# Two half turns of the keys, scores in own banks, and a new order of a slot's work in the front block

### What does this kernel compute?

```python
def reference(x, ...):
    h = tok(x, emb_2, emb_3, emb_4)           # hashed 2-, 3-, 4-grams: three gathers, summed, / 4
    h = h + attn(_layernorm(h), ...)          # front block
    h = h + ffn(_layernorm(h), ..., edge_index)   # 262144 edges plus 16384 loops, then experts
    h = h + head_attention(_layernorm(h), ...)
    return h + depth_mlp(_layernorm(h), ...)

# attn, for x of 64 x 256 x 64 and K = 32 phases
key_phase   = tanh(tanh(x @ kw1.T + kb1) @ kw2.T + kb2) * PI
query_phase = tanh(tanh(x @ qw1.T + qb1) @ qw2.T + qb2) * PI
value = x @ vw.T + vb
mem_real, mem_imag = cumsum(cos(key_phase) * value), cumsum(sin(key_phase) * value)
retrieved = sum_k(mem_real * cos(query_phase) + mem_imag * sin(query_phase))
out = retrieved / sqrt(positions * K)
```

### Which lines change?

The turned keys get two banks instead of four; every turn of the keys is done in two halves, and VectorE releases the second when the first has been used. The scores get two banks of their own, `val` two buffers. TensorE's order in a step becomes: transposes, scores of the slot ahead, first projection, transposes of the slot two ahead, second projection and value, node table, output of the slot ahead, embedding. ScalarE's order follows. The second normalisation moves from VectorE to ScalarE as scale and bias, with the bias (`shift`) from VectorE. The roots stand at a step's end. The value bias comes from three bf16 rows that sum to it exactly, against ones in bf16, instead of an f32 matmul; the helper is `exact_rows`, below. VectorE's parts of a step stand at 0, 0.9 and 3.2 stages after it begins, instead of 0, 1.6 and 3.2.

```diff
@@ -265,18 +265,21 @@
         x0, x1 = sb("x0", [P, 2, SB, D]), sb("x1", [P, ST, D])
         xt = sb("xt", [P, T])
         hid, u, phi = sb("hid", [P, 2, T]), sb("u", [P, 2, T]), sb("phi", [P, 2, T])
-        val, sm = sb("val", [P, 2, SB, D]), sb("sm", [P, SB, 384])
+        val, sm = sb("val", [P, 2, 2, SB, D]), sb("sm", [P, SB, 384])
+        v_bias, ones = sb("vbias", [P, D], BF16), sb("ones", [P, P], BF16)
+        vb_part, vb_rest, vb_kept = (sb("vb" + n, [P, D]) for n in ("part", "rest", "kept"))
+        shift = sb("shift", [P, TILES])
...
-        turned = ps("turned", [P, COLS])
-        p_a, p_b, p_c, p_d = (ps("p" + n, [P, 512]) for n in "abcd")
+        turned = ps("turned", [P, COLS // 2])
+        p_a, p_b, p_c, p_d, p_e, p_f = (ps("p" + n, [P, 512]) for n in "abcdef")
...
         p_hid, p_ph = (p[:].rearrange("p (kq t) -> p kq t", kq=2) for p in (p_b, p_c))
-        p_sc = (p_b, p_c)
+        p_sc = (p_e, p_f)
         p_v, p_o = p_d[:, 0:T], p_d[:, T:]
         out_p = p_o.rearrange("p (t d) -> p t d", d=D)
...
@@ -380,15 +383,11 @@
             evict(0)
             squares(0, 0)
+            root(0, 0)
+            one_set()
             act.wait_ge(s_weights, 16)
             for s in range(STEPS):
                 before, last = s - 1, s - 2
-                if is_slot(s):
-                    root(s, 0)
-                if is_slot(last):
-                    root(last, 1)
-                if s < STEPS - 1:
-                    one_set()
                 if is_slot(before):
                     act.wait_ge(s_fold, before + 1)
@@ -396,9 +395,27 @@
                 if is_slot(s):
                     act.wait_ge(s_xt_p, s + 1)
                     a.activation(xt[:], p_xt, ACT.Copy).then_inc(s_xt, 1)
+                    act.wait_ge(s_hid_p, s * 2 + 2)
+                    for kq in range(2):
+                        a.activation(hid[:, kq], p_hid[:, kq], ACT.Tanh, bias=W("q_b1" if kq else "k_b1")).then_inc(s_hid, 1)
+                if is_slot(last):
+                    act.wait_ge(s_shift, last + 1)
+                    for t in range(ST):
+                        col = slice(last * ST + t, last * ST + t + 1)
+                        ins = a.activation(x1[:, t], h[:, last * ST + t], ACT.Identity, scale=std[:, 1, col], bias=shift[:, col])
+                    ins.then_inc(s_x1, 1)
+                if is_slot(s):
+                    act.wait_ge(s_ph, s * 2 + 2)
+                    act.wait_ge(s_phi, s)
+                    for kq in range(2):
+                        a.activation(u[:, kq], p_ph[:, kq], ACT.Tanh, bias=W("q_b2" if kq else "k_b2")).then_inc(s_u, 1)
                 if is_slot(last):
                     act.wait_ge(s_x1_p, last + 1)
                     a.activation(xts[:, last * 2:last * 2 + 2], p_x1.rearrange("p (t n) -> p t n", t=2), ACT.Copy).then_inc(s_x1t, 1)
+                if is_slot(s):
+                    act.wait_ge(s_v, s + 1)
+                    a.activation(val[:, s % 2].rearrange("p two b d -> p (two b d)"), p_v, ACT.Copy).then_inc(s_val, 1)
+                if is_slot(last):
                     act.wait_ge(s_tab_p, last + 1)
                     a.activation(tab[:, slot(last)], p_tab.rearrange("p (t r) -> p t r", r=ROW), ACT.Copy).then_inc(s_tab, 1)
                 if is_slot(before):
@@ -408,21 +425,17 @@
                         if t == ST - 1:
                             ins.then_inc(s_res, 1)
                     act.wait_ge(s_res, before + 1)
-                if is_slot(s):
-                    act.wait_ge(s_hid_p, s * 2 + 2)
-                    for kq in range(2):
-                        a.activation(hid[:, kq], p_hid[:, kq], ACT.Tanh, bias=W("q_b1" if kq else "k_b1")).then_inc(s_hid, 1)
-                    act.wait_ge(s_v, s + 1)
-                    a.activation(val[:].rearrange("p two b d -> p (two b d)"), p_v, ACT.Copy).then_inc(s_val, 1)
-                    act.wait_ge(s_ph, s * 2 + 2)
-                    for kq in range(2):
-                        a.activation(u[:, kq], p_ph[:, kq], ACT.Tanh, bias=W("q_b2" if kq else "k_b2")).then_inc(s_u, 1)
                 if is_slot(s + 1):
                     evict(s + 1)
                 if is_slot(before):
                     squares(before, 1)
                 if is_slot(s + 1):
                     squares(s + 1, 0)
+                    root(s + 1, 0)
+                if is_slot(before):
+                    root(before, 1)
+                if s < SLOTS:
+                    one_set()
         @block.vector
         def _(dve):
@@ -475,17 +488,26 @@
                 for n, name in enumerate(("att_src", "att_dst")):
                     ch.step(v.tensor_tensor(wide[:], gat, repeat(W(name), 2), ALU.mult)); ch.settle()
                     ch.step(v.tensor_reduce(wx[:, :, 16 + 4 * n:20 + 4 * n], wide[:].rearrange("p two (h e) -> p two h e", e=EXPERTS), AX.X, ALU.add)); ch.settle()
+                ch.step(v.memset(ones[:], 1.0))
+                def do(ins):
+                    ch.step(ins)
+                    ch.settle()
+                exact_rows(do, v, v_bias[:], W("v_b"), vb_part[:], vb_rest[:], vb_kept[:], C)
                 dve.sem_inc(s_wx, 1)
             def normed(s, ln):
                 dve.wait_ge((s_std0, s_std1)[ln], s + 1)
                 ch.step(v.reciprocal(std[:, ln, slot(s)], std[:, ln, slot(s)])); ch.settle()
+                if ln == 1:
+                    v.tensor_tensor(shift[:, slot(s)], away[:, 1, slot(s)], std[:, 1, slot(s)], ALU.mult).then_inc(s_shift, 1)
+                    return
                 for t in range(ST):
                     col = slice(s * ST + t, s * ST + t + 1)
-                    to = x1[:, t] if ln else x0[:, t % 2, t // 2]
-                    ins = v.tensor_scalar(to, h[:, s * ST + t], away[:, ln, col], std[:, ln, col], ALU.add, ALU.mult)
-                ins.then_inc((s_x0, s_x1)[ln], 1)
+                    ins = v.tensor_scalar(x0[:, t % 2, t // 2], h[:, s * ST + t], away[:, 0, col], std[:, 0, col], ALU.add, ALU.mult)
+                ins.then_inc(s_x0, 1)
             def split(j):
@@ -504,7 +526,7 @@
                 if part == 0 and is_slot(s - 1):
                     dve.wait_ge(s_u, (s - 1) * 2 + 2)
                     v.scalar_tensor_tensor(out=u[:], in0=u[:], scalar=C("fold"), in1=u[:], op0=ALU.mult, op1=ALU.max).then_inc(s_fold, 1)
-                if part == 2 and s == 0:
+                if part == 0 and s == 0:
                     score_weights()
                 if part == 1:
                     if is_slot(s):
@@ -523,61 +545,60 @@
                 while at[0] < STEPS * 3:
                     s, part = divmod(at[0], 3)
-                    if step_time(s) + part * 1.6 > stages:
+                    if step_time(s) + (0, 0.9, 3.2)[part] > stages:
                         break
                     attention(s, part)
                     at[0] += 1
-            def exchange(arr, step, lo_from=None):
+            def exchange(arr, step):
                 pairs = lambda t: t.rearrange("p (n two d) -> p n two d", two=2, d=step)
-                a = pairs(kept[arr][now[0]])
-                left, right = a[:, :, 0, :], a[:, :, 1, :]
-                o = pairs(kept[arr][1 - now[0]])
-                if lo_from is not None:
-                    left = pairs(lo_from)[:, :, 0, :]
-                    ch.step(v.tensor_copy(right, pairs(lo_from)[:, :, 1, :]))
+                a, o = pairs(kept[arr][now[0]]), pairs(kept[arr][1 - now[0]])
+                ch.step(v.tensor_tensor(o[:, :, 0, :], a[:, :, 0, :], a[:, :, 1, :], ALU.min))
+                ch.step(v.tensor_tensor(o[:, :, 1, :], a[:, :, 0, :], a[:, :, 1, :], ALU.max))
+                finish(arr)
+            def exchange_turned(arr, step):
+                width = COLS // 2 if arr == "k" else P
+                for half in range(2 if arr == "k" else 1):
+                    cols = slice(half * width, half * width + width)
+                    pairs = lambda t: t.rearrange("p (n two d) -> p n two d", two=2, d=step)
+                    a, o, back = pairs(kept[arr][now[0]][:, cols]), pairs(kept[arr][1 - now[0]][:, cols]), pairs(turned[:, 0:width])
+                    turns[0] += 1
+                    dve.sem_inc(s_turn_go, 1)
+                    if arr == "k":
+                        between(done[0] + 0.6 + 0.6 * half)
+                    dve.wait_ge(s_turned, turns[0])
+                    ch.step(v.tensor_copy(a[:, :, 1, :], back[:, :, 1, :])); ch.settle()
+                    ch.step(v.tensor_tensor(o[:, :, 0, :], back[:, :, 0, :], a[:, :, 1, :], ALU.min))
+                    ch.step(v.tensor_tensor(o[:, :, 1, :], back[:, :, 0, :], a[:, :, 1, :], ALU.max))
                     ch.settle()
-                ch.step(v.tensor_tensor(o[:, :, 0, :], left, right, ALU.min))
-                ch.step(v.tensor_tensor(o[:, :, 1, :], left, right, ALU.max))
+                finish(arr)
+            def finish(arr):
                 ch.settle()
                 now[0] = 1 - now[0]
```

(107 more changed lines are left out.)

### What did one profiled run look like?

One profiled execution on the slowest core, in us unless ns is written; L12 is line 12 of the kernel. 1 busy time (PEld: TensorE's weight loads), 2 busy tenths in 40 slices (PEclk: granted clock), 3 DMA queues, 4 the chain that ended last, 5 costly groups with the idle time before them and its releaser, 6 DMA issues. The chain is left out here.

```text
span 3708.2 us, 65279 instructions
## 1 busy us (share of the span) xinstructions
PE 2823.1 (76%) x21085; PEld 2386.7 (64%) x21085; DVE 2908.5 (78%) x5994; ACT 2239.8 (60%) x3840; POOL 2342.0 (63%) x2290
## 2 busy tenths in 40 slices
PE   3665666665999999999999999999999600077748
PEld 2454544544888888888888888888888500045436
DVE  8877777773888888888888888888888857777764
ACT  2444445445877877777877777777778212245523
POOL 7887556404777777777777777777777657333311
PEclk7556656556999999999999999999999855566669
DMA  2111001002222222222222222222222123100001
GB/s 73 23 24 23 18 18 18 13 13 49 49 48 48 52 48 50 48 48 48 52 50 48 48 48 48 48 48 48 48 48 48 22 80 95 30 0 0 0 0 45
DMA packets 157458, 144.92 MB, mean 39 GB/s; under 512 B 71192, under 2 KB 133032, under 8 KB 156728
## 3 DMA queue, kind: packets, MB, share of 16 engines
q1 hardware_dynamic: 88608, 109.56, 8.9%
q0 software_dynamic: 68768, 34.45, 7.8%
HBM read 93.03 MB, written 50.82 MB: 39 GB/s over the span
## 5 line engine op out<-in xcount | busy, mean ns | idle before, releaser
L861 POOL DMA_INDIRECT es_got<-node_table,late x1632 | 1577.5, 967 | 497.2 <-issue 497.2
L941 PE MATMUL es_pgot<-hash_space,es_pick 128*128 128x256 bf16 x13056 | 1513.6, 277 | 16.4 <-ACT es_pick L879 16.4
L941 PEld LDWEIGHTS es_pgot<-hash_space,es_pick 128*128 128x128 bf16 x13056 | 1301.6, 100 | 184.2 <-issue 16.9
L875 ACT ACTIVATE es_pick<-es_away,consts 128x512 bf16<-128x512 f32 x1088 | 680.4, 712 | 7.1 <-DMA es_away<-sorted_keys 6.7
L345 POOL DMA_INDIRECT fr_ring<-in_emb,fr_rows x384 | 482.9, 1258 | 222.1 <-issue 112.1
L879 ACT ACTIVATE es_pick<-es_pick,consts 128x4096 bf16<-128x4096 bf16 x136 | 503.8, 3705 | 0.9
L1043 DVE TENSOR_TENSOR es_hot<-es_iota,late 128x1024 bf16<-128x1024 f32 x272 | 331.5, 1219 | 26.7 <-DVE es_st L1083 25.7
L1044 DVE TENSOR_TENSOR es_hot<-es_iota,late 128x1024 bf16<-128x1024 f32 x272 | 329.9, 1213 | 0.0
L1025 DVE TENSOR_REDUCE es_got<-es_prod 128x32 f32<-128x512 f32 x272 | 277.3, 1019 | 39.6
L1023 DVE TENSOR_TENSOR es_prod<-es_pgot,es_own 128x512 f32<-128x512 f32 x272 | 187.2, 688 | 122.0 <-PE es_pgot L941 84.6
L907 ACT ACT_TABLE_LOAD x64 | 82.1, 1283 | 300.5 <-PE ex_phid L948 300.5
(11 more groups left out here) (345 smaller groups left out, 4722.1 us busy)
## 6 DMA issues: line engine op xcount, KB each, us to landing
es_away<-sorted_keys SPq DMA_DIRECT2D x68, 512.0 KB
es_got<-node_table,late POOLq DMA_INDIRECT x1632
edge_states<-es_st SPq DMA_DIRECT2D x68, 384.0 KB, 2.5
expert_outputs<-ex_y SPq DMA_DIRECT2D x64, 256.0 KB
gt_y<-expert_outputs SPq DMA_DIRECT2D x8, 2048.0 KB, 8.6
fr_ring<-in_emb,fr_rows POOLq DMA_INDIRECT x384, 2.5
out_dram<-h SPq DMA_DIRECT2D x1, 4096.0 KB, 16.0
weights<-in_weights SPq DMA_DIRECT2D x1, 2110.0 KB, 13.5
```

The lines of the kernel that those rows point to most:

```text
L861: pool.indirect_dma_start(out=got[:, r, k, :], out_offset=None, in_=table_dram, in_offset=bass.IndirectOffsetOnAxis(ap=src[:, n, k:k + 1]. ...
L875: a.activation(pick[:, r, half, k], away[:, r, half * 4 * P:half * 4 * P + 4 * P], ACT.Square, bias=C("away")[:, k:k + 1]).then_inc(s_act, 1)
L941: mm = pe.matmul(p_got[:, q, c * 256:c * 256 + 256], pick[:, r, q // 2, k, at * P:at * P + P], parts[:, part, k], start=(k == 0 and part = ...
```

### How fast was the old version?

| what | before |
|---|---|
| time, median of 3 | 3701.69 us |
| profiled execution | 3710.04 us, span 3708.2 us |
| VectorE busy, 0 to 837 us | 637.83 us |
| TensorE busy, 0 to 837 us | 507.49 us |
| ScalarE busy, 0 to 837 us | 382.63 us |
| GpSimd busy, 0 to 837 us | 484.93 us, the last gather before 744 us |
| granted TensorE clock, 93 to 837 us | 0.57 to 0.65 of full speed |
| end of the last key stage, of the front block | 821.6 us, about 872 us |

### Faster or slower?

Change in run time: +0.63%.

The changed kernel takes 3731.36 us (median of 10 runs, 3721.86 to 3737.80), the kernel before 3707.56 us (10 runs). The ratio is 1.0063, with a 95% interval of 1.0049 to 1.0076: slower by 0.6%, about 24 us. Forecast were 3615 us.

The account below looks back on a forecast made before the run. VectorE, which runs the sort, was taken to set the front stage's end, with later stages unchanged. Sum: 65 + 10 + 26 - 15 - 3 = 83 us less and some more, about 3615 us, range 3580 to 3655.

Parts of the forecast that it names:

- The tanh is ready long before its fold: Front stage, VectorE's wait for the second tanh: 5 to 10 us of 72.9 stay, 65 us less in the sum.
- the 75 us that the prediction gave it: Front stage, forecast gain of the new order: the sum's terms of 65 us (tanh waits) and 10 us (root waits).
- The second normalisation leaves VectorE: Front stage, VectorE: 31 slots of four operations at 336 ns give way to one short product, saving about 26 us.
- 35 to 50 us of waits for roots stay: Front stage, VectorE's waits for square roots: some 2 us stay in most slots, 35 to 50 us against 51.9.
- The forecast of 10 to 11 us from the mask's end to the root: Front stage slot: tanhs and projections drop out between mask and root, leaving 10 to 11 us of 16.
- The half turns cost 10 to 20 us: Turns of the keys: handshake and three more instructions paid twice, 0.7 to 1.2 us a turn, 10 to 20 us more.
- The strongest way to the other side: TensorE sits in a half turn, each of 32 roots comes 5 us later: about 3720 us; slower had chance 0.04.
- the forecast's 3 us for the bias rows: The exact bias rows were to cost about 3 us once.

### Why was the prediction wrong?

**The main cause.** The second layer normalisation, 4 operations a slot, was moved from VectorE to ScalarE and put behind the first tanh, while TensorE's fixed order has the transposes of its result ahead of the second projection. So in 27 slots TensorE stood still for about 2.2 us (60.6 us in all) in the middle of the chain that leads from one slot's root to the next one's, and behind this gap it ran at half clock. Put back on VectorE, and nothing else, the kernel took 3618.2 us instead of 3731.4. With the normalisation left on ScalarE but put ahead of the first tanh, where ScalarE was idle, the kernel took 3611.9 us. The kernel before took 3707.6 us. So the move's place in the order costs 113 to 119 us, and that turned a gain of 90 us or more into a loss of 24.

**Most of it is the clock.** In the changed kernel the granted clock was 0.50 to 0.55 (0.50 is 1.2 instead of 2.4 GHz) between 1.3 and 3.3 us after each of these 27 waits, whether it had been 1.00 during the wait (16 of them) or 0.50. In one slot the value projection then took 1.22 us where it took 0.71 with no such wait, the embedding of the next slot 2.87 where it took 1.50. With two unneeded matmuls a slot in the gap, the order unchanged, the clock was 1.00 behind every one of 28 waits, although the work behind the wait began as late as before, and the kernel took 3654.7 us: 77 of the 119 us. The other 43 us are the difference to the kernel with the normalisation ahead of the first tanh; that they are the price of the wait itself is argued and not shown by a run. The mean granted clock of 93 to 744 us was no lower in the changed kernel (0.62) than in the one before (0.61): what was lost is the higher clock, 0.73 to 0.74, that the new order has when TensorE does not stop there.

The Trainium skill, "TensorE: Matmul & The Clock Gate", section "HAM oscillation — how this bites in real kernels", describes a matmul kernel whose TensorE waits again and again between short pieces of work, and starts each piece at the low clock. This trace agrees in kind, with 0.50 to 0.55 behind all 27 waits and a mean of 0.62 over 93 to 744 us against 0.74 with the gap filled. It differs in length: the waits on that page are about 3 to 5 us, these are 2.25 us.

Point by point:

- *The tanh is ready long before its fold, 5 to 10 us of 72.9 stay.* Right, and more so: 1.6 us stayed. Scores in own banks and two value buffers do what the argument said. With this order and without the move, the kernel was 126 us faster than with the half turns alone (3618.2 against 3743.8), more than the 75 us that the prediction gave it.
- *The second normalisation leaves VectorE and saves about 26 us.* This step failed. VectorE's busy time for it did fall by about 26 us (from 63.8 us for both normalisations to 32.6 + 5.2), but VectorE was not what the slot waited for. The prediction priced the operation where it left and not where it arrived: 1.43 us on ScalarE, between the tanh and everything behind it on TensorE. At this place the move cost 113 us. At its best place, ahead of the tanh, it gained 6 us (3611.9 against 3618.2), within the spread of the runs, so the 26 us did not show in the time even there.
- *35 to 50 us of waits for roots stay.* They were 94.7 us in the changed kernel. With the normalisation back on VectorE they were 34.8 us. The forecast of 10 to 11 us from the mask's end to the root, instead of 16, was right there: in the 14 slots without a turn of the keys the median was 9.8 us (16.2 in the kernel before). In the changed kernel it was 13.7 us: in one slot TensorE began to load the weights of the output 2.2 us after the mask's end (611.8 against 609.6) and ran at half clock.
- *The half turns cost 10 to 20 us.* Mis-sized: alone, in the kernel before, they cost 35 us. VectorE's waits for the turned keys grew by 14.4 us and its operations on them by 7.4 us, which together is just above the forecast; the waits for tanh and roots, which were not in it, grew by another 8 us (79.1 and 60.7 us, 72.9 and 58.6 before). In the changed kernel the waits for turned keys rose to 116 us, mainly because TensorE was late with its slot when a turn was asked for; with the normalisation back on VectorE they were 55.5 us. With the keys turned in quarters, two banks in alternation, the changed kernel gained only 6 us.
- *The strongest way to the other side: TensorE sits in a half turn and each root comes later.* The end was on that side, and near the 3720 us given for it, but by another mechanism, so the number is luck: TensorE sat in a wait for ScalarE. The forecast had no term for the clock at all, though 0.57 to 0.65 of full speed stood in the profile before.

**Rival theories that fell.** That the new order gained nothing, because one slot's chain still holds the same work: the kernel with the normalisation back on VectorE is 126 us below the one with the half turns alone. That the half turns ate the gain: they cost 35 us. That ScalarE is simply too loaded: with the same load ahead of the first tanh, the kernel took 3611.9 us.

**What stays open.** The shares of clock and order, 77 and 43 us, come from one way to fill the gap, which also adds 1.39 us of TensorE work in the slot that was read. What the bias rows and the new stage offsets give alone was not tried, so the 126 us and the forecast's 3 us for the bias rows can't be split further. Putting the next slot's embedding, eviction and squares ahead of the output made the changed kernel 52 us faster; how much of that was a shorter chain and how much the clock (0.67 instead of 0.62) is not separated.

### What carries over to other kernels?

Where several engines work through fixed orders, price a moved operation where it arrives: find who waits for its result, and what stands behind that wait on the same engine. Put it into the receiving engine's idle time ahead of the next thing in the chain, not behind it. And look at the granted clock on both sides of each TensorE wait inside the chain: here a short gap cost more by the slower work behind it than by its own length (77 of 119 us).

### What did the hardware show that was not expected?

- In the slot that was read, TensorE worked for 4.3 us, waited for 2.2 us, and the granted clock went from 1.00 to 0.50 within 1.3 us after the work began again; with 1.06 us of the wait left open it was 1.00 there. Work that serves nothing, two 128x256 matmuls a slot, made the kernel 77 us faster.
- The length of the wait alone does not decide it. With the next slot's embedding ahead of the wait, TensorE waited 2.49 us in 27 slots: between 1.3 and 3.3 us after the wait the granted clock was 1.00 in 7 of them, and 0.50 to 0.52 in the other 20.
- With the shorter slots the granted clock went from 0.62 to 0.73 with the normalisation on VectorE and 0.74 with it ahead of the tanh, and the turns of the keys gained from it too: eight transposes took 1.04 us where they took 1.91.
